# Silu on ScalarE in the FFN of the first own tile, no state copies for the last one, and new orders of work

### What is the reference?

```python
x = x + gnn(layernorm(x), adj)
x = x + ffn(layernorm(x))

# gnn
h = relu(adj @ x @ gcn_w + gcn_b)
h = layernorm(h) * ln_g + ln_b
xc, z = split(h @ w_in)                      # 2 x 256 channels
u = silu(causal_conv4(xc) + conv_b)
dbc = u @ w_xp                               # rank 8, then B and C with 16 states each
dt = softplus(dbc[:, :8] @ w_dt + b_dt)
h_t = exp(dt * A) * h_(t-1) + dt * B * u     # 256 channels x 16 states, 2048 steps
y = (h_t . C + u * D_skip) * silu(z)
return y @ w_out

# ffn, 8 experts of 341 hidden units, the best two of each row count
gates = top2(softmax(x @ router_w.T))
h = silu(x @ w1.T) * (x @ w3.T)
return sum over e of gates[e] * (h[e] @ w2[e].T)
```

### What does the change do?

In own tile 0 ScalarE now computes Silu of h1 as in own tile 1; `step` on VectorE and the factor 0.5 go, and TensorE's next h1 waits for ScalarE's read. Silu is not in the table of Exp, so that the tables are loaded around it. The copies of the last columns of the scan into `state` are left out for own tile 1. The orders of all engines are written anew; below are the parts of ORDER that are spoken of (whole lines, the rest is left out) and all of the code.

```diff
--- before
+++ after
@@ tables and orders @@
-EXP_LN, EXP_TANH, SILU, SOFTPLUS = "natural_log_exp_and_others", "exp_and_others", "silu_and_others", "softplus"
+EXP_LN, SILU, SOFTPLUS = "natural_log_exp_and_others", "silu_and_others", "softplus"
...
-        load_adj:6-7@2 load_b:2-3@0 load_adj:0-4@3 load_own:0@0 load_adj:5-6@3 store_b:0@1 load_b:0-3@1 load_adj:7@3
-        load_adj:0-1@4 load_b:4@1 load_adj:2-4@4 load_b:5-6@1 load_adj:5@4 load_b:7@1 store_b:0@2 load_adj:6@4 store_c:0@0
-        load_adj:7@4 load_b:0-3@2 load_c:0@0 load_b:4-5@2 store_b:0@3 load_ffn:0@0 load_b:6-7@2 load_ffn:1-3@0 load_b:0-5@3
+        load_b:1-3@0 load_adj:0-4@3 store_b:0@1 load_adj:5@3 load_b:0@1 load_adj:6@3 load_b:1-3@1 load_adj:7@3
+        load_adj:0-2@4 load_b:4-6@1 load_own:0@0 load_b:7@1 load_adj:3@4 store_b:0@2 load_adj:4@4 store_c:0@0 load_adj:5-6@4
+        load_b:0-2@2 load_c:0@0 load_b:3-4@2 load_adj:7@4 load_ffn:0@0 load_b:5-6@2 load_ffn:1-2@0 store_b:0@3 load_b:7@2
...
-        own.y_skip:0@1 own.y:0-1@1 own.up3:4@0 own.y:2-6@1 own.up1:5@0 own.up3:5@0 own.y:7@1 own.w_out:0@1 own.down:4-5@0
-        own.x_turn:0@1 own.up1:0@1 own.route:0@1 own.up1:1@1 own.up3:0-1@1 own.up1:2-5@1 own.up3:2-3@1 own.down:0-1@1
+        own.up1:0-1@0 own.up3:0-2@0 own.up1:2-3@0 own.y_skip:0@1 own.y:0-2@1 own.down:0-2@0 own.up3:3@0 own.y:3-5@1
+        own.up1:4@0 own.up3:4@0 own.y:6@1 own.up1:5@0 own.y:7@1 own.up3:5@0 own.w_out:0@1 own.down:3-4@0 own.x_turn:0@1
+        own.down:5@0 own.up3:0-1@1 own.route:0@1 own.up1:0-2@1 own.up3:2@1 own.up1:3-5@1 own.down:0@1 own.up3:3@1
...
-        x:0-1@4 own.z:0@1 decay:2-7@3 xp:0@4 decay:8-13@3 soft:0-1@4 decay:14-16@3 own.x_turn:0@0 own.route:0@0
-        decay:17-19@3 own.silu:0@0 decay:20-23@3 own.silu:1@0 decay:24-25@3 own.top_exp:0@0 decay:26@3 own.silu:2@0 fade:0@4
-        decay:27-31@3 own.silu:3@0 decay:0-7@4 own.silu:4@0 decay:8-31@4 own.silu:5@0 own.x_turn:0@1 own.silu:0-2@1
-        own.route:0@1 own.silu:3-5@1 own.top_exp:0@1""",
+        graph_h:0@4 decay:24-30@2 fade:0@3 decay:31@2 x:0-1@4 own.z:0@1 decay:0-5@3 xp:0@4 decay:6-9@3 soft:0-1@4
+        decay:10-13@3 own.x_turn:0@0 own.route:0@0 decay:14-19@3 own.silu:0@0 decay:20-24@3 own.silu:1@0 decay:25-31@3
+        fade:0@4 own.top_exp:0@0 decay:0-3@4 own.silu:2@0 decay:4-27@4 own.silu:3@0 decay:28-31@4 own.silu:4-5@0
+        own.x_turn:0@1 own.route:0@1 own.silu:0-5@1 own.top_exp:0@1""",
...
-        sum:12-13@3 dtu:0-1@4 after:0@4 own.norm:0@0 after:1@4 sum:14-17@3 own.top:0@0 sum:18-19@3 own.step:0@0 sum:20@3
-        own.hidden:0@0 sum:21-23@3 own.step:1@0 sum:24@3 own.hidden:1@0 sum:25-26@3 own.step:2@0 own.gates:0@0
-        own.hidden:2@0 sum:27-31@3 own.mix:0@0 own.step:3@0 sum:0-1@4 scan:0-1@4 sum:2-3@4 scan:2-3@4 own.hidden:3@0
-        own.prod:0@1 sum:4-5@4 scan:4-5@4 sum:6-7@4 scan:6-7@4 own.prod:1@1 sum:8-9@4 scan:8-9@4 sum:10-11@4 scan:10-11@4
-        own.prod:2@1 sum:12-13@4 scan:12-13@4 sum:14-15@4 scan:14-15@4 own.step:4@0 own.prod:3@1 sum:16-17@4 scan:16-17@4
-        sum:18-19@4 scan:18-19@4 own.hidden:4@0 own.prod:4@1 sum:20-21@4 scan:20-21@4 sum:22-23@4 scan:22-23@4 own.prod:5@1
-        own.prod:7@1 own.step:5@0 own.gate_y:0@1 own.hidden:5@0 own.rows:0@1 own.norm:0@1 own.mix:1-2@0 own.hidden:0@1
+        dtu:1@4 sum:11-18@3 own.top:0@0 sum:19-21@3 own.hidden:0@0 sum:22@3 own.hidden:1@0 sum:23-31@3 own.gates:0@0 sum:0@4
+        scan:0@4 sum:1@4 scan:1@4 sum:2-3@4 scan:2@4 own.hidden:2@0 scan:3@4 own.prod:0@1 sum:4@4 scan:4@4 sum:5-7@4
+        sum:22-23@4 scan:22-23@4 own.prod:5@1 sum:24@4 scan:24@4 sum:25-27@4 scan:25-27@4 own.hidden:3@0 own.prod:6@1
+        sum:28@4 scan:28@4 sum:29-31@4 scan:29-31@4 own.prod:7@1 own.hidden:4@0 own.gate_y:0@1 own.mix:0@0 own.rows:0@1
+        own.hidden:5@0 own.norm:0@1 own.mix:1-2@0 own.hidden:0-1@1 own.top:0@1 own.hidden:2-3@1 own.gates:0@1
...
@@ -235,7 +235,7 @@
             act_fade pool_fade act_decay pool_drive dve_drive dve_sum dve_ring pool_state
             pe_z act_z2 dve_carry dve_prod pe_y dve_yg pe_wo
             dve_bn2 dve_st2 pool_ve2 pool_rs2 dve_xn2 pe_xt act_now pe_rt act_lg dve_top8 act_neg act_te dve_r dve_gate
-            pe_h1 pe_h3 act_th dve_a1 dve_hid pe_w2 dve_mix""".split()
+            pe_h1 pe_h3 act_th dve_hid pe_w2 dve_mix""".split()
         S = {n: sem(n) for n in names}
         ld_x = [sem(f"ld_x{q}") for q in range(JT // XPIECE)]
         ld_adj = [sem(f"ld_adj{i}") for i in range(ADJ_BUFS)]
@@ -445,10 +445,8 @@
                         pe.wait_ge(S["ld_ffn"], 16 * len(ffn_loads))
                         spare_free(pe, len(USES))
                         spare_free(pe, len(USES) + 1)
-                    elif k < LAST:
-                        pe.wait_ge(S["dve_a1"], k * NG + i)
                     elif i < len(banks):
-                        pe.wait_ge(S["dve_a1"], k * NG)
+                        pe.wait_ge(S["act_th"], k * NG)
                     else:
                         pe.wait_ge(S["act_th"], k * NG + i - len(banks) + 1)
                     for s, (e, m) in enumerate(GROUPS[i]):
@@ -497,17 +495,17 @@
             loaded = [EXP_LN]
             act.preload_act_table_set(EXP_LN)
 
-            def table(*names):
-
-                if loaded[0] not in names:
-                    act.preload_act_table_set(names[0])
-                    loaded[0] = names[0]
+            def table(name):
+
+                if loaded[0] != name:
+                    act.preload_act_table_set(name)
+                    loaded[0] = name
 
             def piece(what, i, k):
                 T, W, b = WIDTH[k], LEAD[k], k % 2
                 if what == "a_exp":
                     act.wait_ge(S["ld_cst"], 16)
-                    table(EXP_LN, EXP_TANH)
+                    table(EXP_LN)
                     act.activation(a_neg[:], a_log, ACT.Exp).then_inc(S["act_a"], 1)
                 elif what == "x_rows":
                     rows = slice(i * XPIECE, (i + 1) * XPIECE)
@@ -620,12 +618,8 @@
                     if at >= THS:
                         act.wait_ge(S["dve_hid"], at - THS + 1)
                     bank_ = H1_OF[k][i % len(H1_OF[k])][0:M, :]
-                    if k < LAST:
-                        table(EXP_TANH, SILU)
-                        act.activation(th[0:M, at % THS, :], bank_, ACT.Tanh, scale=0.5).then_inc(S["act_th"], 1)
-                    else:
-                        table(SILU)
-                        act.activation(th[0:M, at % THS, :], bank_, ACT.Silu).then_inc(S["act_th"], 1)
+                    table(SILU)
+                    act.activation(th[0:M, at % THS, :], bank_, ACT.Silu).then_inc(S["act_th"], 1)
 
             for what, i, k in order("act"):
                 if what.startswith("own."):
@@ -745,7 +739,9 @@
                 if what == "prod":
                     at = PAIRS * k + i
                     dve.wait_ge(S["dve_ring"], 2 * (c * NS + (i + 1) * PAIR))
-                    dve.tensor_copy(state[:, :, i * PAIR:(i + 1) * PAIR], hs[:, :, :, P - 1].rearrange("p n h -> p h n")).then_inc(S["dve_carry"], 1)
+                    if k < LAST:
+                        dve.tensor_copy(state[:, :, i * PAIR:(i + 1) * PAIR], hs[:, :, :, P - 1].rearrange("p n h -> p h n"))\
+                           .then_inc(S["dve_carry"], 1)
                     dve.wait_ge(S["ld_c"], 16 * (k + 1))
                     if at >= PRODS:
                         ko, io = divmod(at - PRODS, PAIRS)
@@ -791,20 +787,11 @@
                     dve.reciprocal(rp[:], sum_of[:, 0:1]).then_inc(S["dve_r"], 1)
                     dve.wait_ge(S["dve_r"], r + 3)
 
-                    dve.tensor_scalar(gate[:], picked, rp[:], 0.5 if k < LAST else 1.0, ALU.mult, ALU.mult).then_inc(S["dve_gate"], 1)
-                elif what == "step":
+                    dve.tensor_scalar(gate[:], picked, rp[:], None, ALU.mult).then_inc(S["dve_gate"], 1)
+                elif what == "hidden":
                     M = HT[GROUPS[i][0][1]]
                     at = k * NG + i
                     dve.wait_ge(S["act_th"], at + 1)
-                    dve.scalar_tensor_tensor(th[0:M, at % THS, :], th[0:M, at % THS, :], 1.0, H1_OF[k][i % len(H1_OF[k])][0:M, :],
-                                             ALU.add, ALU.mult).then_inc(S["dve_a1"], 1)
-                elif what == "hidden":
-                    M = HT[GROUPS[i][0][1]]
-                    at = k * NG + i
-                    if k < LAST:
-                        dve.wait_ge(S["dve_a1"], at + 1)
-                    else:
-                        dve.wait_ge(S["act_th"], at + 1)
                     dve.wait_ge(S["pe_h3"], at + 1)
                     if at >= HIDS:
                         dve.wait_ge(S["pe_w2"], at - HIDS + 1)
```

More of the change, by code:

```diff
@@ L71 @@
     "sp": """
-        load_x:0@0 load_w:1@0 load_x:1-2@0 load_adj:0-1@0 load_x:3@0 load_adj:2-3@0 load_adj:0@1 load_cst:0@0 load_adj:1-2@1
-        load_w:0@0 load_adj:3-7@1 load_adj:0-2@2 store_b:0@0 load_adj:3-4@2 load_b:0@0 load_adj:5@2 load_b:1@0
```

(75 more changed lines are left out.)

### What does the profiler show before the change?

One profiled execution on the slowest core, in us unless ns is written; L12 is line 12 of the kernel. 1 busy time (PEld: TensorE's weight loads), 2 busy tenths in 40 slices (PEclk: granted clock), 3 DMA queues, 4 the chain that ended last, 5 costly groups with the idle time before them and its releaser, 6 DMA issues.

```text
span 247.8 us, 3115 instructions; the slowest of 8 cores (240.2 to 247.8 us)
## 1 busy us (share of the span) xinstructions
PE 195.8 (79%) x734; PEld 122.8 (50%) x734; DVE 172.7 (70%) x615; ACT 159.6 (64%) x298; POOL 154.3 (62%) x99
## 2 busy tenths in 40 slices
PE   7599999999998874999994998447965434398994
PEld 3385655554454332443453444246965321186994
DVE  2533103854483757869999974999999999995345
ACT  2522517698899967986965669989666645530540
POOL 0000002898089849999847796999999999901000
PEclk9689999999999975699998589757597955559999
DMA  5999949999289999782899723257224220000000
GB/s 112 277 300 320 300 140 268 240 284 336 70 226 282 246 303 257 141 286 79 248 260 276 288 93 127 105 148 276 87 85 157 99 85 1 0 0 5 11 3 11
DMA packets 12863, 42.33 MB, mean 171 GB/s; under 512 B 1510, under 2 KB 2102, under 8 KB 12332
## 3 DMA queue, kind: packets, MB, share of 16 engines
...
## 4 chain that ended last, share of the span: by engine, by line
DVE 30%; PE 20%; DMA 15%; ACT 12%; issue 12%; POOL 5%; SPq 3%; POOLq 0%; ACTq 0%; DVEq 0%
DMA adj_sb<-in_adj 12%; DVE drive L734 9%; DVE HS L720 6%; PE SPARE L389 5%; DVE drive L740 5%; POOL drive L844 5%; ACT RING L591 4%; ACT L503 4%; DMA b_row<-b_rows 4%; PE SPARE L456 2%; PE HS L356 2%; SPq L314 2%; DVE prod L753 2%; PE SPARE L471 2%; DVE out_sb L818 2%
## 5 line engine op out<-in xcount | busy, mean ns | idle before, releaser
L844 POOL TENSOR_TENSOR drive<-dtu,b_row 128x768 f32<-128x768 f32 (+2 forms) x80 | 151.2, 1922 | 62.8 <-DMA b_row<-b_rows 45.2
L591 ACT ACTIVATE RING<-after,a_neg 128x512 f32<-128x512 f32 (+2 forms) x160 | 89.0, 595 | 32.1 <-DVE HS L720 24.5
L740 DVE SCALAR_TENSOR_TENSOR drive<-RING,drive 128x256 f32<-128x256 f32 (+2 forms) x96 | 49.4, 553 | 21.5 <-POOL drive L844 12.8
L356 PE MATMUL GRAPH<-adj_sb,xn 128*128 128x512 f32 (+2 forms) x128 | 49.1, 536 | 3.3 <-DMA adj_sb<-in_adj 3.3
L356 PEld LDWEIGHTS GRAPH<-adj_sb,xn 128*128 128x128 f32 x128 | 25.3, 202 | 24.5 <-issue 17.4
L389 PE MATMUL SPARE<-h_t,w_tap 128*128 128x384 f32 (+2 forms) x80 | 33.8, 579 | 2.1 <-DVE dtu L695 1.5
L734 DVE CUSTOM_DVE_ANT_0 drive<-RING,drive,faded 128x256 f32<-128x256 f32 (+1 forms) x64 | 33.0, 541 | 2.1 <-POOL faded L855 1.1
L425 PE MATMUL OWNB<-prod,consts 128*128 128x256 f32 x64 | 22.3, 492 | 15.4 <-DVE prod L753 15.4
L503 ACT ACT_TABLE_LOAD x21 | 26.9, 1283 | 10.3 <-PE SPARE L401 4.9
L720 DVE TENSOR_TENSOR_SCAN HS<-RING,state,drive 128x128 f32<-128x128 f32 x64 | 27.8, 477 | 0.1
L389 PEld LDWEIGHTS SPARE<-h_t,w_tap 128*128 128x128 f32 x80 | 16.9, 215 | 18.1 <-issue 12.3
...
## 6 DMA issues: line engine op xcount, KB each, us to landing
...
```

The source lines that it names most:

```text
L356: pe.matmul(GRAPH_OF[k][:, 0:T], xn[:, i, :], src[:, i % PIECE[k], :], start=(i == 0), stop=(i == JT - 1))\
L591: act.activation(RING[at % RINGS][:, 0:T], after[:, b, h, 1:T + 1], ACT.Exp, scale=a_neg[:, h, n:n + 1])\
L740: dve.scalar_tensor_tensor(mine[:, 0:W], ring[:, 0:W], 1.0, mine[:, 0:W], ALU.mult, ALU.mult, accum_out=into[:, h, n:n + 1]).then_inc(S["d ...
L844: pool.tensor_tensor(drive[:, at % DRIVES, :, 0:T], dtu[:, k % 2, :, 0:T], over(rows[:, i % B_STATES[k], :].unsqueeze(1), [P, HALVES, T]), ...
```

### What were the times without the change?

| | us |
|---|---|
| time, median of 3 runs | 249.39 |
| lowest and highest run | 249.29, 252.53 |
| the profiled execution's own time | 249.72 |
| its span on the slowest core | 247.8 |
| spans of the 8 cores | 240.2 to 247.8 |
| TensorE busy | 195.8 (79%) |
| VectorE busy | 172.7 (70%) |
| ScalarE busy | 159.6 (64%) |
| GpSimd busy | 154.3 (62%) |

### Did it help?

Slower: a run takes 2.0% more time than it did.

The changed kernel takes 255.04 us (median of 6 runs) against 249.5 us for the kernel before, beside which it ran: a ratio of 1.0199, 95% interval 1.0136 to 1.0261. It is about 2% slower. The ratio leaves out the runs in which one half of the chip showed a lower clock and a longer span, so that it is not exactly that of the two medians. The profiled execution took 253.47 us; its slowest core has a span of 251.7 us (247.8 before).

A forecast was written before the change was run, and what follows sets the result against it. GpSimd and VectorE were taken as both full, the last product ending no earlier than about 220.0 us unless the drives start earlier. Sum: 249.4 - 2.5 - 1.9 + 1.0 + 1.0 = 247.0 us, range 242.5 to 251.0.

The forecast's parts named there:

- the order of the loads: Chunk 1: loads 5 to 7 of B go before adjacency pieces, easing GpSimd's 3.33 us wait; 2.5 us gained.
- VectorE's saved time: Six steps and eight state copies gone from VectorE, some 4 to 5 us; at most 1.9 us reach the end.
- the table loads: About seven more on ScalarE around Silu, 9 us; pairs in the fourth chunk may cost VectorE 1 us.
- the end: Last h3 of own tile 0 behind the last y, before w_out: 1.5 us added, part hidden, 1.0 booked.
- The three terms behind the first drive of chunk 3: VectorE's saved time, 1.9 us gained; the table loads, 1.0 lost; the end, 1.0 lost.
- The strongest way to the other side: Four table pairs starve VectorE by 1.5 us each, B's rows no earlier: 254.5 us; over 2% slower given 0.12.

### Why was the prediction wrong?

The prediction said 247.0 us, range 242.5 to 251.0, a gain of 1%; the kernel became 2.0% slower. Its sum had one term for the order of the loads, one for VectorE's saved time, one for the table loads and one for the end.

**The main cause of the loss** is where two loads stand. The queue of loads works its list in order. Pieces 5 and 6 of chunk 3's adjacency rows, which the kernel before issued at 48.2 us on its slowest core, stand in the new order behind the store of chunk 1's B, which waits for ScalarE until 63.3 us. They go out then, among the loads of B, and the last piece (7), issued at 71.0 us, lands behind them at 81.8. TensorE, also in order, waits 4.41 us for it on the slowest core (then does the products at a lower clock, see the last section). Two new orders pass this wait on. On TensorE the second half of x of chunk 2 (products from which u and B are made), which the kernel before did ahead of these products, now stands behind them: its end moves from 75.4 to 86.2 us (mean of the cores). On ScalarE the copy of chunk 3's product now stands ahead of decays of chunk 1 and of x and B of chunk 2: ScalarE waits 2.5 us for it in the mean (not at all before), and VectorE then waits for the decays. The store of chunk 2's B comes 2.8 us later and the state after chunk 1 3.9 us later. How much goes by x and how much by the copy is not shown: with x moved ahead on both engines it ended at 77.6 us, but a new wait on ScalarE, 4.2 us before the relu behind the copy, took its place, and the ratio was 1.026.

That it is these two loads was shown by moving them. With pieces 5 and 6 alone put back ahead of the store, all else as changed, the kernel took 252.09 us against 251.24 for the kernel before (ratio 1.0037, 0.9996 to 1.0077), so that they are worth about 1.6 of the 2.0 per cent. With the two put behind the first four loads of B, later still, it took 1.032 times the kernel before, though B's rows came early in it and TensorE's wait had grown from 3.1 to 7.2 us (means): it is the wait for the pieces that costs.

**The step that failed: the order of the loads.** The prediction looked at three loads of B that pass pieces of the adjacency matrix, and booked 2.5 us of gain, since GpSimd had waited 3.33 us for such a row and its drives then run back to back. The loads of B did come early: in the changed kernel the drives at that place wait 2.36 us for VectorE and not for B. But the first row of chunk 1's B, which now goes out behind piece 5, comes late instead: GpSimd waits 4.30 us for it on the slowest core, where it waited 0.45. And the same diff moved two pieces behind a store that waits, and this was not read. From the start to the first drive of chunk 3 the changed kernel is 4.4 us later (142.1 against 137.7, means), where 2.5 us sooner was booked.

**VectorE's saved time.** The prediction said that of 4 to 5 us at most 1.9 reach the end, since GpSimd's drives are full; they were to come behind the last drive, VectorE ending its last product about 2.7 us after it in place of 4.6. The first half held: the last 15 drives took 34.76 us (34.71 before). The gain did not come: the last product ended 4.60 us after the last drive on the slowest core (4.61 before), and 4.64 in the mean of the cores (4.07 before). On both of these cores VectorE still had the sums and scans of two states to do then, and in the changed kernel it waited there for a decay that stood behind the table loads shown below:

```profile
221.22 0.62 DVE L728 CUSTOM_DVE_ANT_0 drive<-RING,drive,faded 128x384 f32<-128x384 f32 x1 [0.83 <-ACT RING L589]
```

From the first drive of chunk 3 to the end of the last drive, where 1.0 of loss was booked for the table loads, it was 76.6 us against 77.1, means over the cores: 0.4 us gained.

**The table loads.** Seven more were counted and eight came (29 against 21). A pair around a Silu holds ScalarE for 3.2 us; the timeline of ScalarE of the changed kernel:

```profile
217.18 1.28 ACT L501 ACT_TABLE_LOAD   x1
218.48 0.59 ACT L622 ACTIVATE th<-SPARE 85x512 f32<-85x512 f32 x1
219.09 1.28 ACT L501 ACT_TABLE_LOAD   x1
220.38 1.92 ACT L589 ACTIVATE RING<-after,a_neg 128x512 f32<-128x512 f32 x3
```

The Trainium skill ("ScalarE: Activation LUTs", What ACT_TABLE_LOAD costs) puts a switch at about 1283 ns of load and 1380 ns of drain. The trace agrees on the load, and shows no drain: from load to Silu and from Silu to load it is 0.02 us, so that a switch costs 1.30 us here. In the new orders all that lies between the first drive of chunk 3 and the end came to a loss of 0.2 us, so that the loads cost little there net of VectorE's saved work; the two were not measured apart. In the old orders they cost much: with the code of the change in the old orders the kernel took 1.029 times as long, VectorE of its slowest core waiting 13.7 us for decays after 138 us in place of 4.9. The Silu is dear by itself, and the orders written for it hide it.

**The end.** 1.0 us was booked for the last h3 of own tile 0 behind the last y. From the last product to the end it took 25.85 us against 25.79, means over the cores, so that next to nothing of it came. The three terms behind the first drive of chunk 3 add up to 0.1 us booked and 0.2 measured (107.1 against 106.9), but this is luck: the gain that did not come and the losses that did not come cancel.

**The strongest way to the other side** was 254.5 us, by Silu's table pairs starving VectorE. That time nearly came, but not by that way: the changed kernel takes 107.1 us from the first drive of chunk 3 to its end and the kernel before 106.9, so that the Silu with all that goes with it comes out even in these orders, and the loss lies ahead of it. In the old orders that way is the real one, as the 13.7 us of waits for decays show.

A first theory after the result fell too. Chunk 0's first drive is 4.0 us late, as much as the loss, and six products of chunk 1 moved ahead of chunk 0's chain can cost that: moved alone in the kernel before they made it take 1.016 times as long. But with the old first part put back in the changed kernel the drive was back at 42.4 us (41.2 before) and the ratio still 1.019, and with the two loads moved the first drive stayed late (45.1 us) and the time came back. With those two loads moved, the late start of chunk 0 is absorbed before chunk 1 ends: its state comes at 103.0 us, 102.9 before.

What stays open is the last 0.4 per cent, whose interval (0.9996 to 1.0077) reaches down to no difference, and why the late orders hide the table loads only behind the chunk 2 they were written with: with the old orders up to the end of chunk 2 and the new ones from there, the kernel took 1.011 times as long, 110.2 us of it from chunk 3's first drive to the end, with 8.9 us of VectorE waiting for decays on the slowest core in place of 6.1.
